# A decoder layer on one core: quantisation factors ahead of the root, half of the scaling and the residual's norm on ScalarE

### What does this kernel compute?

```python
def _rmsnorm(x, g):
    return g * (x * jax.lax.rsqrt(jnp.mean(x * x, axis=-1, keepdims=True) + EPS))

def _act_quant(x):
    scale = 127.0 / jnp.clip(jnp.max(jnp.abs(x), axis=-1, keepdims=True), 0.0001, None)
    return jnp.clip(jnp.round(x * scale), -128, 127) / scale

def _ternary_quant(w):
    s = jnp.mean(jnp.abs(w))
    return jnp.round(jnp.tanh(w / (s + EPS))) * jnp.arctanh(s)

def _linear_bit(x, w, g):
    return jnp.einsum('bsd,od->bso', _act_quant(_rmsnorm(x, g)), _ternary_quant(w))

# x: 8 x 56 rows of 256; w1, w2: 1024 x 256; w3: 256 x 1024
x = _layernorm(x + self_attention(x))
x = _layernorm(x + cross_attention(x, ctx, tok))       # scores in a window of 128 keys
h = jax.nn.silu(_linear_bit(x, w1, g1)) * _linear_bit(x, w2, g2)
x = _layernorm(x + _linear_bit(h, w3, g3))
```

### What does the change do?

The factor of a row is now the smaller of two: 127 by the row's maximum, worked out ahead of the root, and the root by a constant; one operation behind the root is left before the scaling, and the factors that undo it are worked out after the scaling. The squares get their scale in ScalarE's activation, so that the mean of squares needs one addition. The normalised residual (`x2`) is written by ScalarE as residual times root, without subtracting the mean, since a layer norm of the sum follows. The second half of each hidden row is scaled on ScalarE, the first on VectorE. The orders of the four engines' streams in cross-attention and behind it are changed.

```diff
 # VectorE
 def gain_x(t):
     link(nc.vector.tensor_reduce(fs[:, t, 2:4], xg[:, t % 2, :, :], AXX, ALU.max, apply_absolute_value=True))
+    link(nc.vector.reciprocal(fs[:, t, 6:8], fs[:, t, 2:4]))
+    link(nc.vector.tensor_scalar(fs[:, t, 6:8], fs[:, t, 6:8], 127.0, None, ALU.mult))
 def quant_x(t):
     v.wait_ge(s_rstd[1], t + 1)
-    link(nc.vector.tensor_scalar(f[:, 4:6], f[:, 2:4], root, 1e-4, ALU.mult, ALU.max))
-    link(nc.vector.reciprocal(f[:, 6:8], f[:, 4:6]))
-    link(nc.vector.tensor_scalar(f[:, 8:10], f[:, 6:8], root, 127.0, ALU.mult, ALU.mult))
+    link(nc.vector.scalar_tensor_tensor(f[:, 8:10], rstd[:, 1, t, 1:2].broadcast_to([R, 2]), 127.0 / 1e-4, f[:, 6:8], ALU.mult, ALU.min))
     for g in range(2):
         nc.vector.tensor_scalar(xg[:, t % 2, g, :], ..., f[:, 8 + g:9 + g], MAGIC, ALU.mult, ALU.add).then_inc(s_xq, 1)
-def norm2(t):
+def worth_x(t):
+    link(nc.vector.tensor_scalar(f[:, 4:6], f[:, 2:4], rstd[:, 1, t, 1:2], 1e-4, ALU.mult, ALU.max))
     link(nc.vector.scalar_tensor_tensor(f[:, 10:12], f[:, 4:6], 1.0 / 127.0, watan[0:R, 0:2], ALU.mult, ALU.mult))
     nc.vector.tensor_scalar(f[:, 14:15], f[:, 10:11], 0.5, None, ALU.mult).then_inc(s_f, 1)
-    mark(nc.vector.scalar_tensor_tensor(f[:, 15:16], f[:, 10:11], 0.5, f[:, 11:12], ALU.mult, ALU.mult))
-    normal(1, t, res[:, t % 2, :], x2[:, t, :], s_x2)
+    link(nc.vector.scalar_tensor_tensor(f[:, 15:16], f[:, 10:11], 0.5, f[:, 11:12], ALU.mult, ALU.mult))
+    mark(nc.vector.tensor_scalar(f[:, 20:21], f[:, 15:16], 127.0 / 1e-4, None, ALU.mult))
+    nc.vector.tensor_scalar(f[:, 19:20], f[:, 15:16], F ** -0.5, None, ALU.mult).then_inc(s_fh, 1)
 def max_h(t):
     v.wait_ge(s_hsq, 2 * t + 2)
-    mark(nc.vector.tensor_tensor(f[:, 20:21], f[:, 15:16], f[:, 15:16], ALU.mult))
-    link(nc.vector.tensor_tensor(f[:, 19:20], f[:, 16:17], f[:, 17:18], ALU.add))
-    link(nc.vector.scalar_tensor_tensor(f[:, 19:20], f[:, 19:20], 1.0 / F, f[:, 20:21], ALU.mult, ALU.mult))
-    nc.vector.tensor_scalar(f[:, 21:22], f[:, 19:20], RMS_EPS, None, ALU.add).then_inc(s_ms, 1)
+    nc.vector.scalar_tensor_tensor(f[:, 21:22], f[:, 16:17], RMS_EPS, f[:, 17:18], ALU.add, ALU.add).then_inc(s_ms, 1)
 def largest(k):
     if hf:
         link(nc.vector.tensor_reduce(fs[:, t, 18:19], row[:, 512:1025], AXX, ALU.max, apply_absolute_value=True))
+        link(nc.vector.reciprocal(fs[:, t, 25:26], fs[:, t, 18:19]))
+        link(nc.vector.tensor_scalar(fs[:, t, 25:26], fs[:, t, 25:26], 127.0, None, ALU.mult))
 def quant_h(t):
     v.wait_ge(s_rr3, t + 1)
-    link(nc.vector.tensor_tensor(f[:, 23:24], f[:, 22:23], f[:, 15:16], ALU.mult))
-    link(nc.vector.tensor_scalar(f[:, 24:25], f[:, 18:19], f[:, 23:24], 1e-4, ALU.mult, ALU.max))
-    link(nc.vector.reciprocal(f[:, 25:26], f[:, 24:25]))
-    link(nc.vector.tensor_scalar(f[:, 26:27], f[:, 25:26], f[:, 23:24], 127.0, ALU.mult, ALU.mult))
+    nc.vector.scalar_tensor_tensor(f[:, 26:27], f[:, 22:23], f[:, 20:21], f[:, 25:26], ALU.mult, ALU.min).then_inc(s_qh, 1)
+def worth_h(t):
+    link(nc.vector.tensor_tensor(f[:, 23:24], f[:, 22:23], f[:, 15:16], ALU.mult))
+    link(nc.vector.tensor_scalar(f[:, 24:25], f[:, 18:19], f[:, 23:24], 1e-4, ALU.mult, ALU.max))
+    link(nc.vector.scalar_tensor_tensor(f[:, 27:28], f[:, 24:25], 1.0 / 127.0, watan[0:R, 2:3], ALU.mult, ALU.mult))
 # ScalarE
 def square_h(k):
-    nc.scalar.activation(junk[:, 512:1024], hraw[...], ACT.Square, accum_out=fs[:, t, 16 + hf:17 + hf])
+    nc.scalar.activation(junk[:, 512:1024], hraw[...], ACT.Square, scale=fs[:, t, 19:20], accum_out=fs[:, t, 16 + hf:17 + hf])
+def scale_x2(t):
+    act.wait_ge(s_rstd[1], t + 1)
+    nc.scalar.activation(x2[:, t, :], res[:, t % 2, :], ACT.Copy, scale=rstd[:, 1, t, 0:1]).then_inc(s_x2, 1)
+def scale_h(k):
+    act.wait_ge(s_qh, t + 1)
+    nc.scalar.activation(hg[:, t % 2, 1, 0:512], hg[:, t % 2, 1, 0:512], ACT.Copy, bias=MAGIC, scale=fs[:, t, 26:27]).then_inc(s_hq[1], 1)
```

```diff
 # ScalarE
 tanh_w(0)
+take_nope(4)
 xexp(0)
-tanh_w(1)
-take_nope(4)
 xexp(1)
...
+tanh_w(1)
 tanh_w(2)
...
 # VectorE, behind the last maximum of cross-attention
 xmaxima(15)
-quant_h(0)
+worth_h(0)
+xrecip(14)
 scale_h(0)
-xrecip(14)
-hidden(3)
 largest(2)
-scale_h(1)
+add2(2)
 xrecip(15)
-largest(3)
-add2(2)
 stats2(2)
 gain_x(2)
+quant_x(2)
+hidden(3)
...
 # GpSimd
-gain_h(0)
 root(1, 1)
 xnormal(10)
 xnormal(11)
+gain_h(0)
 gain_h(1)
+root_h(0)
 xnormal(12)
-root_h(0)
```

More of the change, by code:

```diff
@@ L219, in decoder @@
         s_xq, s_xqp, s_take, s_x2 = (sem(n) for n in ("s_xq", "s_xqp", "s_take", "s_x2"))
-        s_f, s_uv, s_th, s_h, s_hg, s_hsq, s_ms, s_rr3, s_hq, s_hqp, s_y3, s_r3, s_yo = (sem(n) for n in (
-            "s_f", "s_uv", "s_th", "s_h", "s_hg", "s_hsq", "s_ms", "s_rr3", "s_hq", "s_hqp", "s_y3", "s_r3", "s_yo"))
+        s_f, s_fh, s_uv, s_th, s_h, s_hg, s_hsq, s_ms, s_rr3, s_qh, s_hqp, s_y3, s_r3, s_yo = (sem(n) for n in (
+            "s_f", "s_fh", "s_uv", "s_th", "s_h", "s_hg", "s_hsq", "s_ms", "s_rr3", "s_qh", "s_hqp", "s_y3", "s_r3", "s_yo"))
+        s_hq = [sem(f"s_hq{i}") for i in range(2)]
         s_out = [sem(f"s_out{i}") for i in range(2)]
@@ L546, in turn_h @@
                 t, hf = k // 2, k % 2
-                pe.wait_ge(s_hq, k + 1)
+                pe.wait_ge(s_hq[hf], t + 1)
                 for i in range(4):
@@ L601, in _ @@
                 query(12)
+                query(13)
                 xscores(1)
-                query(13)
+                query(14)
                 xscores(2)
-                query(14)
                 query(15)
+                query(16)
                 xturn(0)
-                query(16)
                 xscores(3)
+                query(17)
                 xturn(1)
-                xscores(4)
-                query(17)
                 xvalues(0)
                 query(18)
+                xscores(4)
+                query(19)
                 xvalues(1)
+                xturn(2)
                 xscores(5)
-                xturn(2)
-                query(19)
+                xturn(3)
+                xscores(6)
                 query(20)
-                xturn(3)
                 xvalues(2)
                 query(21)
-                xscores(6)
+                xscores(7)
                 query(22)
+                xturn(4)
                 xvalues(3)
                 query(23)
-                xturn(4)
-                xscores(7)
+                xturn(5)
+                xvalues(4)
                 context_out(0, 0)
-                xturn(5)
+                xturn(6)
+                xvalues(5)
+                xscores(8)
                 context_out(0, 1)
[L632 to L635, removed]
                 xscores(9)
                 xturn(7)
+                xscores(10)
                 xvalues(6)
-                turn_x(0)
-                xscores(10)
                 xvalues(7)
-                up(0, 1)
+                xscores(11)
                 pe.wait_ge(s_xres, 1)
@@ L645, in _ @@
                 context_out(1, 1)
-                pe.wait_ge(s_h, 1)
-                up(1, 1)
-                xscores(11)
+                turn_x(0)
                 xturn(8)
@@ L651, in _ @@
                 xturn(9)
+                up(0, 1)
+                xscores(13)
                 xvalues(8)
+                xturn(10)
+                xvalues(9)
+                pe.wait_ge(s_h, 1)
+                up(1, 1)
                 pe.wait_ge(s_take, 1)
                 turn_x(1)
-                xscores(13)
-                xturn(10)
-                xvalues(9)
+                xturn(11)
+                xvalues(10)
                 xscores(14)
-                xturn(11)
+                xvalues(11)
                 pe.wait_ge(s_h, 2)
                 up(2, 2)
-                xvalues(10)
                 xscores(15)
-                xvalues(11)
+                pe.wait_ge(s_xres, 2)
+                context_out(2, 0)
                 xturn(12)
+                context_out(2, 1)
+                xturn(13)
+                xvalues(12)
+                xvalues(13)
+                xturn(14)
                 pe.wait_ge(s_h, 3)
                 up(3, 2)
[L668 to L674, removed]
                 xturn(15)
@@ L956, in _ @@
                 tanh_w(0)
+                take_nope(4)
                 xexp(0)
-                tanh_w(1)
-                take_nope(4)
                 xexp(1)
+                take_nope(5)
                 xexp(2)
                 xturned(0)
-                tanh_w(2)
[L964 to L971, removed]
+                xexp(3)
+                take_nope(6)
+                xturned(1)
+                xexp(4)
+                xturned(2)
+                take_context(0)
+                tanh_w(1)
+                tanh_w(2)
                 xexp(5)
                 xturned(3)
+                take_nope(7)
+                xexp(6)
+                xturned(4)
+                take_context(1)
+                xturned(5)
+                tanh_w(3)
+                xexp(7)
```

(177 more changed lines are left out.)

9 lines of the change are left out of this document (3 added, 6 removed).

### Where does the old version spend its time?

How to read it: one execution, slowest core, us unless ns; L and a number is a source line. 1 busy time by engine, 2 the same in 40 slices (tenths; PEclk the granted TensorE clock), 3 DMA queues, 4 the chain that set the end, 5 groups by cost and what they waited for, 6 DMA issues and landing times.

```text
span 165.7 us, 2877 instructions
## 1 busy us (share of the span) xinstructions
PE 141.8 (86%) x967; PEld 99.2 (60%) x967; DVE 117.9 (71%) x287; ACT 97.0 (59%) x269; POOL 70.3 (42%) x72
## 2 busy tenths in 40 slices
PE   7989989998889887998999999999899883946850
PEld 2447865474669665776776766775575552634730
DVE  4075470856758877658476497699999999899860
ACT  0365644473639524898996889559788414771210
POOL 8200980189012343343563555555457402563320
PEclk9999999999999999999999999999999999597555
DMA  4999999991000000000000000000000000000022
GB/s 147 375 360 296 395 343 289 393 327 41 6 2 0 0 0 4 0 0 0 0 4 0 0 2 2 6 0 0 0 0 0 4 0 0 0 2 2 0 61 63
DMA packets 5409, 12.94 MB, mean 78 GB/s; under 512 B 1661, under 2 KB 3294, under 8 KB 4750
## 3 DMA queue, kind: packets, MB, share of 16 engines
q1 hardware_dynamic: 5102, 12.19, 22.0%
q10 hardware_dynamic: 288, 0.52, 1.0%
HBM read 12.25 MB, written 0.46 MB: 77 GB/s over the span
## 4 chain that ended last, share of the span: by engine, by line
DVE 33%; PE 33%; ACT 16%; issue 10%; POOL 3%; DMA 2%; SPq 0%; DVEq 0%; POOLq 0%; ACTq 0%
PE banks L518 7%; ACT lower L942 6%; PE banks L308 4%; DVE xmax L1327 3%; PE banks L580 3%; PE banks L419 2%; PE banks L371 2%; PE banks L380 2%; ACT big L775 2%; DMA lower<-in_wqk 2%; ACT w_t L808 2%; PE banks L438 2%; DVE stage L1269 2%; POOL big L1586 2%; ACT lower L775 2%
## 5 line engine op out<-in xcount | busy, mean ns | idle before, releaser
L1611 POOL TENSOR_TENSOR lower<-lower,xrec 112x512 f32<-112x512 f32 x16 | 18.4, 1151 | 22.0 <-DVE xrec L1333 21.8
L775 ACT ACTIVATE lower<-banks 128x448 f32<-128x448 f32 (+3 forms) x38 | 18.7, 497 | 13.6 <-PE banks L371 3.8
L942 ACT ACTIVATE lower<-banks,xmax 112x128 f32<-112x128 f32 x64 | 22.6, 373 | 4.6 <-DVE xmax L1327 4.4
L1566 POOL TENSOR_TENSOR rstd<-veps,mhalf 112x1 f32<-112x1 f32 (+1 forms) x12 | 9.4, 781 | 31.4 <-DVE veps L1097 21.4
L580 PE MATMUL banks<-ka,big 128*112 128x128 f32 x128 | 18.0, 284 | 0.0
L580 PEld LDWEIGHTS banks<-ka,big 128*112 128x112 f32 x128 | 14.8, 176 | 3.6 <-issue 3.6
L308 PE MATMUL banks<-cst,lower 112*128 112x112 f32 (+1 forms) x104 | 15.2, 269 | 0.4 <-POOL lower L1611 0.4
L1586 POOL TENSOR_TENSOR big<-lower 64x448 f32<-64x448 f32 x8 | 11.0, 1380 | 10.2 <-DVE lower L1167 10.1
L518 PE MATMUL banks<-wvo,lower 128*112 128x256 f32 x64 | 15.0, 382 | 0.4 <-ACT lower L775 0.4
L900 ACT ACTIVATE stage<-banks 128x448 bf16<-128x448 f32 x12 | 6.5, 543 | 13.8 <-PE banks L308 13.8
L308 PEld LDWEIGHTS banks<-cst,lower 112*128 112x128 f32 (+1 forms) x104 | 11.4, 141 | 4.5 <-issue 2.7
(11 more groups left out here) (147 smaller groups left out, 307.6 us busy)
## 6 DMA issues: line engine op xcount, KB each, us to landing
stage<-in_w_o SPq DMA_DIRECT2D x1, 2048.0 KB, 14.7
stage<-in_w SPq DMA_DIRECT2D x2, 1024.0 KB, 18.7
stage<-in_w_ukuv SPq DMA_DIRECT2D x2, 512.0 KB, 7.4
kv_t<-in_kv_win SPq DMA_DIRECT2D x1, 1024.0 KB, 8.0
kv_n<-in_w SPq DMA_DIRECT2D x1, 1024.0 KB, 23.0
stage<-in_w_uq SPq DMA_DIRECT2D x1, 768.0 KB, 6.3
lower<-in_x_t ACTq DMA_DIRECT2D x2, 256.0 KB, 3.5
lower<-in_wqk SPq DMA_DIRECT2D x2, 256.0 KB, 4.2
```

The source lines that it names most:

```text
L775: return nc.scalar.activation(dst, src, ACT.Copy, scale=scale)
L942: last = nc.scalar.activation(xprob[:, k % 3, i, :], bank[4 + k % 2][0:R, i * WIN:(i + 1) * WIN], ACT.Exp, bias=xmax[:, k % 3, i:i + 1], a ...
L1566: g.tensor_tensor(rstd[:, n, t, 0:w], veps[:, n, t, 0:w], mhalf[:, 0:w], ALU.pow).then_inc(s_rstd[n], 1)
L1611: g.tensor_tensor(xprob[:, k % 3, :, :], xprob[:, k % 3, :, :], xrec[:, k % 3, :].unsqueeze(2).broadcast_to([R, 4, WIN]), ALU.mult).then_i ...
```

### How fast was the old version?

| what | value |
|---|---|
| median of 3 runs | 168.52 us (166.96 to 168.87) |
| the profiled execution | 167.5 us, span 165.7 us |
| PE busy | 141.8 us (86%) |
| DVE busy | 117.9 us (71%) |
| ACT busy | 97.0 us (59%) |
| POOL busy | 70.3 us (42%) |
| mean granted TensorE clock | 0.945 of full speed |

### What happened to the run time?

The edit cost 0.65% of the run time.

The changed kernel takes 169.07 us as the median of 20 runs, against 168.25 us for 20 runs of the kernel before. The ratio is 1.0065, with a 95% interval from 1.0036 to 1.0094: about 1 us slower, where 3 us faster was forecast.

The account below looks back on a forecast made before the run. TensorE was taken to bound the kernel up to about 128 us and VectorE from there to 158 us. Savings of 1.6 + 0.8 + 0.65, about 3 us, from 168.5 us gave 165.4 us, range 161.8 to 168.6 us.

Parts of the forecast that it names:

- What bounds the kernel: Whole kernel: TensorE bounds it up to about 128 us, VectorE from 128 to 158 us.
- What moves to ScalarE: Behind 128 us: second-half scalings of tiles 1 to 3 (1.6 us) and residuals of tiles 2 and 3 (0.8 us) leave VectorE.
- The last tile's way from its root to its scaling: Last tile: one operation before the first scaling instead of four (0.89 us), so about 0.65 us goes.
- The one-column operations are mostly moved, not removed: Small VectorE operations around the root: outside the last tile, added ones cost about what is saved, counted as nothing.
- The postponed tanh and up-projections should neither gain nor lose much where TensorE is full: Stretch up to about 128 us: doing this feed-forward work later has little effect; no gain or loss counted.
- the sign: Whole kernel: faster, by about 3 us; faster by over 1% was given 0.62.
- The rival that was named: ScalarE stuck at a scaling, or hidden products pushed into VectorE's stretch (about 171 us); slower by over 1%: 0.13.
- The scaling's mean of 548 ns: Hidden-row scaling on VectorE: 0.548 us taken as the price of each, about 1.6 us for tiles 1 to 3.

### Why was the prediction wrong?

The main cause: in the order of the attention stage that the change brings, steps of VectorE come to lie under operations of GpSimd that hold them up. In the changed kernel's trace the quantisation of the second tile's input (input 1) loses 1.56 us so, and the factors that undo the scaling of inputs 1 and 2 lose 0.97 and 1.02 us. The order of that stage costs 1.0% of the time (1.0065 / 0.9967), and all new orders together 1.3% (1.0065 / 0.9932), more than the 0.7% that the new operations save in the old orders. Moving only these three steps in VectorE's stream, with every operation and all other streams as in the changed kernel, brought the time from 1.0065 (1.0036 to 1.0094) to 0.9968 of the kernel before (0.9923 to 1.0012); with the whole attention stage in its old order it is 0.9967 (0.9932 to 1.0002).

That these moves give the 1.0% back is measured; how each stall reaches the end is shown only in part. Followed on TensorE, the moves are worth 0.9 us up to 140 us, 0.74 us of it at the quantisation of input 1. The other two stalls came back for the most part as waits of VectorE (its wait for GpSimd's first multiplication grew from 0.78 to 1.42 us, and a wait of 0.88 us for ScalarE's square came up). Another 0.75 us between the two traces lie where TensorE's granted clock was 0.66 in the changed kernel and 1.00 with the moves, and since the changed kernel with only the last stretch, behind 140 us, in the old order also had 1.00, nothing shows that this part comes from the stalls.

One more reserve belongs to it. The stall of 0.97 us has its like in the kernel before (a one-column operation took 1.19 us at 115.00 us, beside GpSimd's multiplication from 114.91 us on). So the three moves also take away a stall that the new order did not bring, and some smaller cost of that order, such as its later feed-forward work, may stand beside the stalls.

1. *What bounds the kernel* was read rightly only in part. The prediction had TensorE up to about 128 us and VectorE from there to 158 us. VectorE is busy for 12.10 of 13 and 15.66 of 17 us behind 128 us in the changed kernel, as it said. But between 107 and 128 us VectorE was busy for 19.70 of 21 us in the kernel before, against 20.11 of TensorE. So in that stretch there was no room on VectorE either, and a late step of it could hold up TensorE.

2. *What moves to ScalarE* was right. Four scalings (2.9 us there) and four residuals (2.0 us) are on ScalarE, which has the room. The last tile's way from its root to its scaling fell from 0.89 to 0.26 us, as forecast (0.65 us).

3. *"The one-column operations are mostly moved, not removed", counted as nothing outside the last tile,* is the term that was mis-sized. With the new operations in the old orders the kernel takes 0.9932 of the time before (0.9883 to 0.9981): 1.1 us saved, not 3. There the four scalings that stay on VectorE and the residuals that left make 4.4 + 1.6 - 2.6 = 3.4 us less in the group rows. But VectorE's busy time from 65 us to the end fell from 78.28 to 77.16 us, by 1.1 us. So 2.3 us came back. Part of it is the count: a tile had 15 small operations (6 for the input, 9 for the hidden row) and has 16. At the 0.15 to 0.2 us that undisturbed ones take, the four more cost 0.6 to 0.8 us. About 1.0 us are longer stalls, those of the scalings left out because the 3.4 us hold them already: 3.6 us from 107 us on against 3.1 before, and between 91 and 107 us 1.3 against 0.8. The rest, 0.5 to 0.7 us, isn't assigned. The saving also depends on the order: in the new orders the same exchange of operations took the time from 1.0221 (1.0125 to 1.0317) to 1.0065, 2.6 us, near the forecast 3.

4. *"The postponed tanh and up-projections should neither gain nor lose much where TensorE is full"* is the step that failed, and it turned the sign: the new orders cost 1.3%, 2.2 us, with the new operations. The order was judged by TensorE's load alone. What it changed was which VectorE operation meets which GpSimd operation. The two quantisations of input 1, 0.61 us when undisturbed, took 2.17 us, since two reciprocals stood right ahead of them and released two normalisations on GpSimd. So the first hidden product came late, and TensorE, nearly full till then, waited 1.38 us for it. The same wait of 1.38 us stands in the trace of the old operations in the new orders (at 113.82 us). The factors behind the quantisation of inputs 1 and 2 came to stand right behind a hidden product, which releases GpSimd's multiplication by g3: a two-column operation of 0.16 us took 1.13 and 1.18 us. In the kernel with the new operations and the old orders the factors of input 2 take 0.16 us and the quantisations of input 1 aren't held up, only the factor ahead of them is, by 0.48 us; the factors of input 1 are held up there too (1.19 us at 115.99 us).

   The Trainium skill, page "SBUF — State Buffer", section "Who interferes with whom", has this as a rule: GpSimd's one pair of SBUF ports is VectorE's second pair, an operation of VectorE with two SBUF inputs (against a GpSimd operation that reads SBUF) or in a two-port mode contends for it, whoever comes first holds it for the whole instruction, and the other is blocked. The trace agrees: the small stalled operations end with GpSimd's (133.27 against 133.25 us), and a product with one operand in PSUM takes 0.68 us beside a GpSimd operation as without one.

5. *The rival that was named*, ScalarE standing in program order at a scaling or hidden products pushed into VectorE's stretch, was on the right side, but it isn't what the runs showed. ScalarE did make TensorE wait 0.96 us for the last context copy, behind a square, and one hidden product did move behind 128 us (from 124.19 to 130.51 us). But with the three steps of VectorE moved that wait is 1.50 us and that product starts at 130.82 us, and the kernel is faster all the same.

6. *The stalls were on the page before.* The scaling's mean of 548 ns held one of 1.00 us among those of 0.49 us, and the prediction took it as the operation's price. It ran beside GpSimd's multiplication at 125.65 us.

That the multiplications by g3 have a part in it is seen with them left out: the changed kernel then takes 0.9759 of the kernel before, and the kernel before itself 0.9826. The first of the three stalls, behind the normalisations, stays there (1.55 us).

### What carries over to other kernels?

Where VectorE and GpSimd both work out of SBUF, an order is judged by which operations of the two meet: a step of VectorE that releases a GpSimd operation is best followed by work with an operand in PSUM or by a reduction (one out of SBUF took 0.68 us at 125.61 us beside GpSimd's operation from 125.40 us on), and not by a small operation on two SBUF operands, which here then cost up to as much as GpSimd's whole instruction. A stall is only worth removing where something waits for it: of three removed here, the one that TensorE waited for gave 0.74 us, the other two 0.16 us together up to 140 us. Before a mean from the groups goes into a sum, the timeline shows whether it holds stalled instances. And work that moves off the engine that bounds the kernel is only worth what its helpers don't put back: here 3.4 us left VectorE and, in the old orders, 1.1 us were gained.

### What did the runs show of the hardware?

That operations of one or two columns are held up like large ones was not expected: 112x1 and 112x2 operations of 0.15 to 0.16 us took up to 1.19 us. Nor was it that so many are hit: a VectorE step that releases an operation of GpSimd is followed at once by VectorE's own next operations, and the one that is held up began as little as a tenth of a microsecond behind GpSimd's (GpSimd 131.99, VectorE 132.09; GpSimd 150.05, VectorE 150.13).

TensorE's granted clock in the last stretch differs between the traces. In the changed kernel's trace TensorE waits 1.95 us ahead of its work at 151.74, and the windows (columns as in the page's windows above) show the clock down from there:

```profile
146.00:150.00 4.00, 2.51 (x21) 1.84 (x18) 3.86 (x9) 2.24 (x5) 1.95 (x3) 1.00 0.01 2
150.00:158.00 8.00, 4.87 (x22) 3.96 (x23) 7.44 (x25) 3.67 (x7) 2.98 (x4) 0.58 0.06 16
```

With the new operations in the old orders no wait of TensorE from 146 us on was over 1 us, and the clock stayed:

```profile
146.00:150.00 4.00, 2.26 (x18) 1.63 (x17) 3.90 (x9) 2.99 (x7) 3.02 (x3) 1.00 0.00 0
150.00:158.00 8.00, 4.24 (x32) 3.14 (x32) 7.11 (x27) 3.29 (x6) 2.41 (x4) 1.00 0.08 20
```

The last down-projection took 2.00 us at the lower level (0.5, which is 1.2 GHz) and 1.08 us at the full one. This is one execution of each. With the three steps of VectorE moved the clock stood at 0.50 between 150 and 158 us too, and that kernel is 1% faster than the changed one all the same, so the clock of that stretch isn't the cause of the result.

Between 140 and 145 us it is an open point. There the clock was 0.66 in the changed kernel's trace and 1.00 with the three moves, and the same up-projection took 1.91 us (from 142.16 us) and 1.03 us (from 141.65 us). The mean granted clock of the compared runs differs too: 0.933 to 0.952 in the changed kernel, 0.945 to 0.966 with the three moves. Against the clock as the whole cause stands the kernel with the last stretch put back: it had 1.00 between 140 and 145 us in its trace, its four runs at 0.954 to 0.963 took 168.06 to 169.44 us and its other runs, at 0.935 to 0.947, 167.43 to 168.87 us, so there the higher clock went with no shorter time. How much of the 1.0% is the clock wasn't separated.
